# Two graph layers on one Trainium2 core: deeper rings, one copy out of PSUM and loops over four pairs in the edge stages

## The chip, the cores and the metric

The kernel runs on one core of a Trainium2 chip. The metric is the device time of one execution in microseconds (us). The engines are named as in the profile: PE (TensorE, matrix products; PEld is its weight load), DVE (VectorE), ACT (ScalarE), POOL (GpSimd) and SP (SyncE, which only issues transfers here). L468 is line 468 of the kernel.

## What is computed

Two message-passing layers over a graph of 100,000 nodes (160 features each: 64 scalars and 32 vectors of 3) and 25,000 edges, each followed by a layer norm. Cut to its core, and with the names of the first layer:

```python
w   = relu(edge_feature @ W_fc1) @ W_fc2              # weights of each edge (224; 192 in layer two, with silu)
xs  = (s @ W_nl0)[dst];  xv = (v @ W_nl1)[dst]        # gathered features of the edge's source
tp  = concat(w0*xs, w3*dot(xv, sh1), w1*xs (x) sh1, w2*xv, w4*cross(xv, sh1))
agg = segment_sum(tp, src, num_segments=N)            # scatter-add over the edges
x   = layernorm(x + gate(agg @ W_out + x @ W_skip))
```

The second layer has the same form with other weights, without the cross product, and with cosine and sine factors in its node part.

## The kernel before

There are four stages in a row: edges of layer one, nodes of layer one, edges of layer two, nodes of layer two. An edge stage handles 98 pairs of tiles of 128 edges (`PAIRS`), a node stage 196 groups of 512 nodes.

In an edge stage each engine runs its own function (`sync_edges`, `pool_edges`, `pe_edges`, `act_edges`, `dve_edges`) over turns. In turn s an engine does parts of different pairs: `s.plus(1)` is the pair after the turn's own. `run_turns` writes the first and the last turns out and puts the rest in a hardware loop whose body holds two turns. Semaphores carry the order between engines.

One pair passes as follows. SP loads the gather indices (`gidx`), the hidden input (`hid`), the keys (`kcol`, `krow`) and the geometry (`geom`). POOL gathers 128 rows twice (L453), three turns ahead. PE brings hidden values and features up (L656 to L659), ACT copies them (L769 to L776), PE multiplies them with the weights into one PSUM region `pWX` (L625, L626): the edge weights W and the features X, side by side. ACT copies X to SBUF (`xs`, L745); DVE multiplies W, which it reads from PSUM, with X (L896 to L909 in layer one, L913 to L922 in layer two). PE must not write the next pair into `pWX` before DVE has finished the products (`products_ready`, L622). PE transposes the products (L635), ACT copies them (L751, L753), PE multiplies with the output weights (L667 to L670), and DVE makes the message (L928, L932). Rows of one key within a pair are summed by a product with a matrix of equal keys (L645 to L647), and ACT copies the sums to `acc` (L761). DVE computes at which row each sum is to be added (`sidx`, L879). POOL adds them to the table `sums` in DRAM by two indirect DMAs (L468), which is called the scatter here.

`sidx` and `acc` have two buffers. DVE at L878 and ACT at L760 wait until the scatter of two pairs back has landed. POOL itself waits before each scatter until the scatter of the pair before has landed (L464), since both may add to the same row.

In layer one SP also fills the table of layer two with zeros: 92 transfers (L347), 90 of them in the loop, one a turn, issued at the start of SP's turn, that is behind the geometry load of the turn before, which waits for DVE's message (L378). Two more stand behind the loop.

Of the kernel before, what the change touches and what calls it, by code (L numbers as in the profile page):

```python
# [18 lines left out]
P = 128  # L19
N_NODES, N_EDGES = 100000, 25000  # L20
S, V = 64, 32
V3 = 3 * V
D = S + V3
# [31 lines left out]
class Turn:  # L55
# [57 lines left out]

def build_gnn(nc, t_in, out):
# [12 lines left out]
    with ctx:  # L127
# [56 lines left out]
        def edge_layer(k):  # L184
# [164 lines left out]
        def sync_edges(sp, L):  # L349
# [3 lines left out]
            def turn(s):  # L353
                if L.k == 0 and not isinstance(s.i, int):
                    zero_part(sp, 1, s.n - 4)
                if L.k == 0 and isinstance(s.i, int) and -4 < s.n < 0:
                    zero_part(sp, 0, ZERO_DMAS[0] + s.n)
                t = s.plus(4)
                if t.exists:
                    b = t.slot(2)  # L360
                    if t.back(2):
                        sp.wait_ge(L.gathered[b], 32 * t.round)
                    sp.dma_start(L.gidx[b][:, :], L.gather_key[:, bass.ds(2 * t.n, 2)]).then_inc(L.gidx_loaded[b], 16)
# [17 lines left out]

            run_turns(sp, PAIRS, 2, 4, 1, turn)

# [58 lines left out]
        def pool_edges(pool, L):  # L442
            def turn(s):
                t = s.plus(3)
                if t.exists:
                    b = t.slot(2)
                    if t.back(2):
                        pool.wait_ge(L.features_up, t.n - 1)
                        if L.k == 1:
                            pool.wait_ge(L.lhs_ready, t.n - 1)  # L450
                    wait_apart(pool, L.gidx_loaded[b], 16 * (t.round + 1))
                    for a in range(2):
                        nc.gpsimd.indirect_dma_start(  # L453
                            L.got[b][:, a, S:S + ROW], None, L.rows, bass.IndirectOffsetOnAxis(ap=L.gidx[b][:, a:a + 1], axis=0)
                        ).then_inc(L.gathered[b], 16)
                t = s.plus(-1)
                if t.exists:
                    b = t.slot(2)
                    pool.wait_ge(L.acc_ready, t.n + 1)
                    pool.wait_ge(L.sidx_ready, t.n + 1)  # L460
                    if t.back(1):

                        u = t.plus(-1)
                        wait_apart(pool, L.scattered[u.slot(2)], 32 * (u.round + 1))  # L464
                    else:
                        pool.wait_ge(L.zeroed, 16 * L.zero_dmas)
                    for a in range(2):
                        nc.gpsimd.indirect_dma_start(  # L468
                            L.sums, bass.IndirectOffsetOnAxis(ap=L.sidx[b][:, a:a + 1], axis=0), L.acc[b][:, a, :], None,
                            bounds_check=TABLE - 1, oob_is_err=True, compute_op=ALU.add,  # L470
                        ).then_inc(L.scattered[b], 16)

            run_turns(pool, PAIRS, 2, 4, 1, turn)

# [134 lines left out]
        def pe_edges(pe, L):  # L609
# [7 lines left out]
            def turn(s):  # L617
                t = s.plus(1)
                if t.exists:
                    pe.wait_ge(L.lhs_ready, t.n + 1)  # L620
                    if t.back(1):
                        pe.wait_ge(L.products_ready, t.n)  # L622
                    for a in range(2):
# [26 lines left out]
                if t.exists:  # L650
                    b = t.slot(2)
                    if t.back(1):
                        pe.wait_ge(L.lhs_ready, t.n)
                    pe.wait_ge(L.gathered[b], 32 * (t.round + 1))
                    wait_apart(pe, L.hidden_loaded[b], 16 * (t.round + 1))
                    mm(pH[0:S, :], fc1[:, :], L.hid[b][:, :], start=True, stop=True)  # L656
# [16 lines left out]

            run_turns(pe, PAIRS, 2, 4, 1, turn)

# [57 lines left out]
        def act_edges(act, L):  # L733
            X = pWX[:, :, L.w:L.w + L.x]
            PT = pPT[:, 0:2 * 512].rearrange("p (a n e) -> p a (n e)", a=2, e=TILE)
# [3 lines left out]
            def turn(s):  # L739
                t = s.plus(1)  # L740
                if t.exists:
                    act.wait_ge(L.wx_done, t.n + 1)
                    if t.back(1):
                        act.wait_ge(L.products_ready, t.n)
                    copy(L.xs[:, :, :], X, cp).then_inc(L.x_ready, 1)  # L745
                t = s
# [9 lines left out]
                if t.exists:  # L756
                    b = t.slot(2)
# [19 lines left out]

            run_turns(act, PAIRS, 2, 4, 1, turn)

# [58 lines left out]
        def dve_edges(dve, L):  # L838
            v = nc.vector
            W = pWX[:, :, 0:L.w]  # L840
            M = pM[:, 0:448].rearrange("p (a w) -> p a w", a=2)
# [11 lines left out]
            def turn(s):  # L853
                t = s
                if t.exists:
                    b = t.slot(2)
                    dve.wait_ge(L.keys_loaded[b], 32 * (t.round + 1))
                    v.tensor_copy(L.key[:, :], L.kcol[b][:, :]).then_inc(L.key_ready, 1)
# [17 lines left out]
                    dve.wait_ge(L.move_ready, t.n + 1)  # L876
                    if t.back(2):
                        dve.wait_ge(L.scattered[b], 32 * t.round)  # L878
                    v.tensor_tensor(L.sidx[b][:, :], L.move[:, :], L.key[:, :], ALU.add).then_inc(L.sidx_ready, 1)  # L879
                t = s.plus(1)  # L880
                if t.exists:
                    b = t.slot(2)
                    dve.wait_ge(L.geom_loaded[b], 16 * (t.round + 1))
                    if L.k == 1:
# [5 lines left out]
                    if t.back(1):  # L890
                        dve.wait_ge(L.pt_done, t.n)
                    xs = L.xs[:, :, 0:S]
                    g = L.geom[b] if L.k == 0 else L.geo_s[b]
                    if L.k == 0:
                        xv = L.xs[:, :, S:S + 160].rearrange("p a (m c) -> p a m c", c=5)
                        v.tensor_tensor(vec3(L.t0[:, :, :]), xv[:, :, :, 0:3], geo(g, 0), ALU.mult).then_inc(L.t0_ready, 1)  # L896
# [14 lines left out]
                    else:  # L911
                        xv = vec3(L.xs[:, :, S:D])
                        v.tensor_tensor(vec3(L.t0[:, :, :]), xv, geo(g, 1), ALU.mult).then_inc(L.t0_ready, 1)  # L913
# [19 lines left out]

            run_turns(dve, PAIRS, 2, 4, 1, turn)

# [198 lines left out]
```

## Time and profile before

| what | value |
|---|---|
| median of 3 runs | 3306.19 us (3304.86 to 3306.92) |
| profiled execution, own time | 3309.78 us |
| its span in the profile | 3308.0 us |
| busy share over the span | PE 73%, DVE 69%, ACT 52%, POOL 69% |
| first scatter of layer one to last | 211.64 to 976.20 us |
| first scatter of layer two to last | 1736.69 to 2370.01 us |
| mean DMA rate | 196 GB/s |

The profile is of one execution. The busy share is the time in which an engine worked; waits of an engine that is not the slowest cost nothing. The two edge stages take some 1400 us together.

### The profile page before, as it was taken

The page shows a single profiled execution, that of the slowest core. Times are in us where ns is not written, and L with a number is a line of the kernel's source. Part 1 is how long each engine was busy: PE and PEld are TensorE (multiplying, and loading weights), DVE is VectorE, ACT ScalarE, POOL GpSimd, SP SyncE. Part 2 cuts the span into 40 slices and gives each one's busy share as a digit, 9 for nine tenths or more (in the row PEclk, how much of TensorE's full clock was granted, in tenths as well). Part 3 has the DMA queues.
Part 4 walks back from the last instruction along what each step waited for, and adds up shares of the span by engine and source line. Part 5 has one row for each costly group of instructions (what it writes and reads, how often), then busy time and mean ns, then how long its engine had stood idle before and what let it go on. Part 6 is the DMA issues. An engine that isn't in the chain of part 4 may idle for free.

```text
span 3308.0 us, 73516 instructions
## 1 busy us (share of the span) xinstructions
PE 2413.5 (73%) x16284; PEld 2127.5 (64%) x16284; DVE 2292.8 (69%) x9814; ACT 1726.4 (52%) x3939; POOL 2291.5 (69%) x3542
## 2 busy tenths in 40 slices
PE   0068888888878778777868778777777777777775
PEld 0046666666657777777756666666576676766675
DVE  0046666666548999999976666666477777777777
ACT  0023333333328888888864444444255555555555
POOL 4046666666657777777768788788577777777776
PEclk9999999999989999999989999999888888888888
DMA  9967777777768888888845555555566666666664
GB/s 393 430 208 166 162 162 155 165 158 164 157 143 290 289 288 292 287 288 292 287 160 72 74 74 72 72 73 72 115 204 210 212 215 208 209 209 211 215 209 166
DMA packets 386775, 647.23 MB, mean 196 GB/s; under 512 B 124352, under 2 KB 213808, under 8 KB 382640
## 3 DMA queue, kind: packets, MB, share of 16 engines
q1 hardware_dynamic: 311472, 579.01, 53.7%
q0 software_dynamic: 75264, 67.79, 15.5%
q8 instruction: 14, 0.23, 0.0%
q14 instruction: 25, 0.20, 0.0%
HBM read 338.68 MB, written 307.92 MB: 195 GB/s over the span
## 4 chain that ended last, share of the span: by engine, by line
POOL 25%; issue 23%; DMA 17%; DVE 13%; PE 7%; ACT 5%; SPq 4%; POOLq 3%; another core or an unknown queue 1%; DVEq 1%; ACTq 0%
DMA sums<-acc,sidx 13%; POOL node_rstd L485 6%; DVE node_stats L942 4%; POOL sums L468 3%; SPq L347 3%; DVE node_t L1002 3%; POOL angle_part L537 2%; POOL got L453 2%; PE wide L625 2%; DMA gidx<-in_dst_cols 2%; ACT node_res L808 2%; POOL angle_rest L538 2%; POOL node_varp L481 1%; PE wide L635 1%
## 5 line engine op out<-in xcount | busy, mean ns | idle before, releaser
L707 PE MATMUL bank<-w_skip_s,node_xT 128*128 128x96 f32 x3136 | 673.6, 299 | 386.4 <-ACT node_xT L800 376.5
L468 POOL DMA_INDIRECT sums<-acc,sidx x392 | 634.6, 1619 | 283.1 <-issue 100.1
L707 PEld LDWEIGHTS bank<-w_skip_s,node_xT 128*128 128x128 f32 x3136 | 519.1, 208 | 464.6 <-ACT node_xT L800 444.8
L808 ACT ACTIVATE node_res<-node_y,node_shift,node_rstd 128x160 f32<-128x160 f32 x1568 | 683.5, 509 | 7.8 <-POOL node_shift L490 6.3
L708 PE MATMUL bank<-w_skip_v,node_xT 128*128 128x96 f32 x3136 | 648.9, 291 | 0.0
L708 PEld LDWEIGHTS bank<-w_skip_v,node_xT 128*128 128x128 f32 x3136 | 519.0, 208 | 0.0
L485 POOL TENSOR_TENSOR node_rstd<-node_varp,minus_half 128x4 f32<-128x4 f32 x392 | 441.9, 1127 | 53.7 <-DVE node_varp L973 31.1
L625 PE MATMUL wide<-w_fc_in_s,hsT 128*128 128x288 f32 (+1 forms) x784 | 277.1, 436 | 253.3 <-DVE prod L909 125.8
L745 ACT ACTIVATE xs<-wide 128x448 f32<-128x448 f32 (+1 forms) x196 | 96.1, 490 | 599.8 <-PE wide L626 599.8
L942 DVE BATCH_NORM_STATS2 node_stats<-node_y 128x6 f32<-128x160 f32 x1568 | 389.4, 308 | 27.6 <-POOL node_y L508 27.5
L1023 DVE SCALAR_TENSOR_TENSOR node_y<-bank,by_cos,node_x 128x160 f32<-128x160 f32 x784 | 243.3, 372 | 236.1 <-ACT node_res L808 209.9
L800 ACT ACTIVATE node_xT<-wide 128x1024 f32<-128x1024 f32 x392 | 393.4, 1004 | 16.4 <-PE wide L697 16.4
L696 PE MATMUL wide<-ident,node_x 128*128 128x128 f32 x1568 | 399.3, 290 | 0.0
L697 PE MATMUL wide<-ident,node_x 128*128 128x128 f32 x1568 | 399.2, 290 | 0.0
L453 POOL DMA_INDIRECT got<-in_x_rows,gidx x196 | 200.3, 1022 | 210.9 <-DMA gidx<-in_dst_cols 150.9
L879 DVE TENSOR_TENSOR sidx<-move,key 128x2 int32<-128x2 f32 x196 | 31.4, 160 | 426.5 <-DMA sums<-acc,sidx 426.5
L625 PEld LDWEIGHTS wide<-w_fc_in_s,hsT 128*128 128x128 f32 x784 | 126.6, 197 | 295.5 <-DVE prod L909 117.8
L508 POOL TENSOR_TENSOR node_y<-node_y,node_x 128x640 f32<-128x640 f32 x196 | 284.9, 1454 | 11.7 <-ACT node_y L793 10.0
L656 PE MATMUL bank<-hid,w_fc 64*64 64x256 f32 (+1 forms) x392 | 128.6, 408 | 210.6 <-DMA got<-in_x_rows,gidx 189.5
L453 POOL DMA_INDIRECT got<-x_rows,gidx x196 | 197.8, 1009 | 77.4 <-issue 66.5
L696 PEld LDWEIGHTS wide<-ident,node_x 128*128 128x128 f32 x1568 | 250.1, 159 | 0.8 <-issue 0.8
L1030 DVE SCALAR_TENSOR_TENSOR node_y<-node_sums,by_sin,node_y 128x160 f32<-128x160 f32 x784 | 245.7, 374 | 0.0
(113 smaller groups left out, 5466.9 us busy)
## 6 DMA issues: line engine op xcount, KB each, us to landing
sums<-zeros SPq DMA_DIRECT2D x32, 2376.0 KB, 54.6
node_sums<-sums SPq DMA_DIRECT2D x196, 384.0 KB, 4.9
sums<-zeros SPq DMA_DIRECT2D x92, 693.0 KB, 4.1
node_x<-in_x_rows SPq DMA_DIRECT2D x196, 322.0 KB, 4.5
x_rows<-node_res SPq DMA_DIRECT2D x196, 322.0 KB, 3.3
node_x<-x_rows SPq DMA_DIRECT2D x196, 322.0 KB, 3.6
node_sums<-sums SPq DMA_DIRECT2D x196, 322.0 KB, 4.0
out_rows<-node_res SPq DMA_DIRECT2D x196, 320.0 KB, 2.3
```

What stands on the lines that cost most here:

```text
L453: nc.gpsimd.indirect_dma_start(L.got[b][:, a, S:S + ROW], None, L.rows, bass.IndirectOffsetOnAxis(ap=L.gidx[b][:, a:a + 1], axis=0)).then_ ...
L468: nc.gpsimd.indirect_dma_start(L.sums, bass.IndirectOffsetOnAxis(ap=L.sidx[b][:, a:a + 1], axis=0), L.acc[b][:, a, :], None, bounds_check= ...
L485: gp.tensor_tensor(node_rstd[b][:, :], node_varp[b][:, :], minus_half[:, 0:J], ALU.pow).then_inc(L.rstd_ready, 1)
L508: gp.tensor_tensor(node_y[b][:, :, :], node_y[b][:, :, :], L.x[b8][:, :, 0:D], ALU.add).then_inc(L.y_ready, 1)
L625: mm(pWX[:, a, 0:end], L.hsT[:, e], fc2_in_s[:, :], start=True, stop=True)
L696: nc.tensor.transpose(xt[:, j * P:(j + 1) * P], L.x[b8][:, j, 0:P], ident[:, :])
L697: last = nc.tensor.transpose(xt[:, (J + j) * P:(J + j + 1) * P], L.x[b8][:, j, D - P:D], ident[:, :])
L707: mm(o[:, 0:96], node_xT[b][:, 0, j, :], ws[:, :], start=True, stop=True)
L708: last = mm(o[:, so:so + V3], node_xT[b][:, 1, j, :], wv[:, :], start=True, stop=True)
L800: f(node_xT[b][:, :, :, :].rearrange("p h n e -> p (h n e)"), xt_psum[b][:, :], ACT.Copy).then_inc(L.xt_ready, 1)
L808: last = f(L.res[b4][:, j, 0:D], node_y[b4][:, j, :], ACT.Identity, bias=node_shift[b][:, j:j + 1], scale=node_rstd[b][:, j:j + 1])
L942: last = nc.vector.bn_stats(node_stats[:, j, :], node_y[t.slot(HALF_RING)][:, j, :])
```

## The change

Four things change, all in the edge stages.

- `sidx` and `acc` get four buffers (`OUT_RING`). DVE and ACT wait for the scatter of four pairs back. The semaphores `scattered` stay two, by even and odd pair, and so does POOL's wait for the pair before.
- ACT copies W and X together from `pWX` to SBUF, into `wx`, which has two buffers. DVE reads both from there. PE waits for that copy (`x_ready`) and not for DVE's products; ACT waits for the products of two pairs back.
- The loops hold four turns (`TURN`). `run_turns` writes the first twelve turns out instead of eight, and at the end seven instead of five. The method `use` gives how often a buffer of a ring has been used.
- The zero fill of the second table is cut into 84 transfers instead of 92, one in each looped turn, and none is left behind the loop.

```diff
-LOOPED = (PAIRS - 4) // 2 * 2 - 4
+TURN = OUT_RING = 4
+LOOPED = (PAIRS - 4) // TURN * TURN - 8
...
+    def use(self, ring):
+
+        return self.unroll // ring * self.i + self.offset // ring
...
-    first = unroll * -(-4 // unroll)
+    first = unroll * -(-5 // unroll)
...
-            L.xs = sb(n("xs"), [P, 2, L.x])
+            L.wx = [sb(n("wx%d" % b), [P, 2, L.w + L.x]) for b in range(2)]
...
-            L.sidx = [sb(n("sidx%d" % b), [P, 2], i32) for b in range(2)]
-            L.acc = [sb(n("acc%d" % b), [P, 2, L.out]) for b in range(2)]
+            L.sidx = [sb(n("sidx%d" % b), [P, 2], i32) for b in range(OUT_RING)]
+            L.acc = [sb(n("acc%d" % b), [P, 2, L.out]) for b in range(OUT_RING)]
...
                 if L.k == 0 and not isinstance(s.i, int):
-                    zero_part(sp, 1, s.n - 4)
+                    zero_part(sp, 1, s.n - 8)
...
# pool_edges
-                        wait_apart(pool, L.scattered[u.slot(2)], 32 * (u.round + 1))
+                        wait_apart(pool, L.scattered[u.slot(2)], 32 * (u.use(2) + 1))
...
# pe_edges
-                        pe.wait_ge(L.products_ready, t.n)
+                        pe.wait_ge(L.x_ready, t.n)
...
# act_edges
-            X = pWX[:, :, L.w:L.w + L.x]
+            WX = pWX[:, :, 0:L.w + L.x]
...
-                    if t.back(1):
-                        act.wait_ge(L.products_ready, t.n)
-                    copy(L.xs[:, :, :], X, cp).then_inc(L.x_ready, 1)
+                    if t.back(2):
+                        act.wait_ge(L.products_ready, t.n - 1)
+                    copy(L.wx[t.slot(2)][:, :, :], WX, cp).then_inc(L.x_ready, 1)
...
-                    if t.back(2):
-                        act.wait_ge(L.scattered[b], 32 * t.round)
+                    if t.back(OUT_RING):
+                        u = t.plus(-OUT_RING)
+                        act.wait_ge(L.scattered[u.slot(2)], 32 * (u.use(2) + 1))
...
# dve_edges
-                    if t.back(2):
-                        dve.wait_ge(L.scattered[b], 32 * t.round)
-                    v.tensor_tensor(L.sidx[b][:, :], L.move[:, :], L.key[:, :], ALU.add).then_inc(L.sidx_ready, 1)
+                    o = t.slot(OUT_RING)
+                    if t.back(OUT_RING):
+                        u = t.plus(-OUT_RING)
+                        dve.wait_ge(L.scattered[u.slot(2)], 32 * (u.use(2) + 1))
+                    v.tensor_tensor(L.sidx[o][:, :], L.move[:, :], L.key[:, :], ALU.add).then_inc(L.sidx_ready, 1)
...
+                    W, X = L.wx[b][:, :, 0:L.w], L.wx[b][:, :, L.w:L.w + L.x]
+                    xs = X[:, :, 0:S]
...
# all five engines
-            run_turns(dve, PAIRS, 2, 4, 1, turn)
+            run_turns(dve, PAIRS, TURN, 4, 1, turn)
```

## Rows read from the trace of the kernel before

**Rows 1.** Stage table, first edge stage: us, busy us, clock, DMA share, GB/s.
```profile
211.60:976.20 764.60, 630.14 (x3645) 526.13 (x3643) 468.07 (x2012) 289.78 (x669) 508.29 (x380) 0.93 0.71 156
```

**Rows 2.** List of waits, 200 to 950 us: total us, times, longest.
```profile
DVE sidx L879 <- DMA sums<-acc,sidx: 229.5, 93, 4.0
PE wide L625 <- DVE prod L909: 125.4, 64, 3.4
```

**Rows 3.** Order of time on POOL, stage one: start, us, instruction, idle before and releaser.
```profile
211.64 1.65 POOL L468 DMA_INDIRECT sums<-acc,sidx  x1 [3.87 <-ACT acc L761]
...
274.99 1.78 POOL L468 DMA_INDIRECT sums<-acc,sidx  x1 [1.74 <-DVE sidx L879]
...
503.48 1.62 POOL L468 DMA_INDIRECT sums<-acc,sidx  x1 [2.19 <-ACT acc L761]
505.41 1.58 POOL L468 DMA_INDIRECT sums<-acc,sidx  x1 [0.30 <-issue]
...
508.62 1.00 POOL L453 DMA_INDIRECT got<-in_x_rows,gidx  x1 [0.30 <-issue]
511.32 1.78 POOL L468 DMA_INDIRECT sums<-acc,sidx  x1 [1.71 <-DVE sidx L879]
513.41 1.57 POOL L468 DMA_INDIRECT sums<-acc,sidx  x1 [0.30 <-issue]
...
519.87 1.62 POOL L468 DMA_INDIRECT sums<-acc,sidx  x1 [2.20 <-ACT acc L761]
...
941.15 1.78 POOL L468 DMA_INDIRECT sums<-acc,sidx  x1 [1.88 <-DVE sidx L879]
...
976.20 1.55 POOL L468 DMA_INDIRECT sums<-acc,sidx  x1 [2.78 <-DMA sums<-acc,sidx]
```

**Rows 4.** Order of time on SP's queue and DVE in the same stretch.
```profile
506.28 0.36 SPq L347 DMA_DIRECT2D sums<-zeros  x1
...
510.44 0.16 DVE L879 TENSOR_TENSOR sidx<-move,key 128x2 int32<-128x2 f32 x1 [3.36 <-DMA sums<-acc,sidx]
...
511.26 0.35 DVE L898 TENSOR_TENSOR t<-xs,geom 128x192 f32<-128x192 f32 x1
...
515.01 0.36 SPq L347 DMA_DIRECT2D sums<-zeros  x1
...
517.12 0.16 DVE L879 TENSOR_TENSOR sidx<-move,key 128x2 int32<-128x2 f32 x1 [1.64 <-DMA sums<-acc,sidx]
```

**Rows 5.** DMA issues, 400 to 900 us: count, KB each, us to landing.
```profile
sums<-zeros SPq DMA_DIRECT2D x63, 693.0 KB, 4.1
```

**Rows 6.** Order of time on POOL, second edge stage.
```profile
1736.69 1.63 POOL L468 DMA_INDIRECT sums<-acc,sidx  x1 [1.24 <-ACT acc L761]
...
2029.17 1.62 POOL L468 DMA_INDIRECT sums<-acc,sidx  x1 [0.30 <-issue]
...
2035.62 1.62 POOL L468 DMA_INDIRECT sums<-acc,sidx  x1 [0.30 <-issue]
...
2370.01 1.56 POOL L468 DMA_INDIRECT sums<-acc,sidx  x1 [2.77 <-DMA sums<-acc,sidx]
```

**Rows 7.** Order of time on PE, stage one.
```profile
501.82 0.64 PE L656 MATMUL bank<-hid,w_fc 64*64 64x256 f32 x2
...
504.30 0.33 PEld L625 LDWEIGHTS wide<-w_fc_in_s,hsT 128*128 128x128 f32 x2
...
509.94 0.52 PE L670 MATMUL bank<-w_out_dc,pT 128*128 128x192 f32 x2
```

**Rows 8.** Groups of instructions, 300 to 900 us: busy us, mean ns, idle before.
```profile
L745 ACT ACTIVATE xs<-wide 128x448 f32<-128x448 f32 x76 | 41.3, 544 | 281.8 <-PE wide L626 281.8
L879 DVE TENSOR_TENSOR sidx<-move,key 128x2 int32<-128x2 f32 x76 | 12.2, 160 | 187.7 <-DMA sums<-acc,sidx 187.7
```

**Rows 9.** Order of time at the start of the second edge stage.
```profile
1713.94 0.99 POOL L453 DMA_INDIRECT got<-x_rows,gidx  x1 [0.30 <-issue]
...
1716.69 1.11 PE L656 MATMUL bank<-hid,w_fc 8*64 8x256 f32 x2 [21.11 <-DMA got<-x_rows,gidx]
```

More of the change, by code:

```diff
@@ L361, in turn @@
                     if t.back(2):
-                        sp.wait_ge(L.gathered[b], 32 * t.round)
+                        sp.wait_ge(L.gathered[b], 32 * t.use(2))
                     sp.dma_start(L.gidx[b][:, :], L.gather_key[:, bass.ds(2 * t.n, 2)]).then_inc(L.gidx_loaded[b], 16)
@@ L380, in turn @@
                                  L.geo_dram[:, bass.ds(2 * L.geo * t.n, 2 * L.geo)]).then_inc(L.geom_loaded[b], 16)
-            run_turns(sp, PAIRS, 2, 4, 1, turn)
+            run_turns(sp, PAIRS, TURN, 4, 1, turn)
         def sync_nodes(sp, L):
@@ L450, in turn @@
                             pool.wait_ge(L.lhs_ready, t.n - 1)
-                    wait_apart(pool, L.gidx_loaded[b], 16 * (t.round + 1))
+                    wait_apart(pool, L.gidx_loaded[b], 16 * (t.use(2) + 1))
                     for a in range(2):
@@ L457, in turn @@
                 if t.exists:
-                    b = t.slot(2)
+                    b = t.slot(OUT_RING)
                     pool.wait_ge(L.acc_ready, t.n + 1)
@@ L470, in turn @@
                             bounds_check=TABLE - 1, oob_is_err=True, compute_op=ALU.add,
-                        ).then_inc(L.scattered[b], 16)
-            run_turns(pool, PAIRS, 2, 4, 1, turn)
+                        ).then_inc(L.scattered[t.slot(2)], 16)
+            run_turns(pool, PAIRS, TURN, 4, 1, turn)
         def pool_rstd(pool, L, t):
@@ L653, in turn @@
                         pe.wait_ge(L.lhs_ready, t.n)
-                    pe.wait_ge(L.gathered[b], 32 * (t.round + 1))
-                    wait_apart(pe, L.hidden_loaded[b], 16 * (t.round + 1))
+                    pe.wait_ge(L.gathered[b], 32 * (t.use(2) + 1))
+                    wait_apart(pe, L.hidden_loaded[b], 16 * (t.use(2) + 1))
                     mm(pH[0:S, :], fc1[:, :], L.hid[b][:, :], start=True, stop=True)
@@ L672, in turn @@
                     last.then_inc(L.m_done, 1)
-            run_turns(pe, PAIRS, 2, 4, 1, turn)
+            run_turns(pe, PAIRS, TURN, 4, 1, turn)
         xt_psum = [wide[0], wide[1]]
@@ L756, in turn @@
                 if t.exists:
-                    b = t.slot(2)
+                    b = t.slot(OUT_RING)
                     act.wait_ge(L.c_done, t.n + 1)
-                    if t.back(2):
-                        act.wait_ge(L.scattered[b], 32 * t.round)
+                    if t.back(OUT_RING):
+                        u = t.plus(-OUT_RING)
+                        act.wait_ge(L.scattered[u.slot(2)], 32 * (u.use(2) + 1))
                     copy(L.acc[b][:, :, :].rearrange("p a w -> p (a w)"), pC[:, 0:2 * L.out], cp).then_inc(L.acc_ready, 1)
@@ L776, in turn @@
                     copy(L.xvT[:, :, :].rearrange("p a e -> p (a e)"), pXT[0:V3, 2 * TILE:4 * TILE], cp).then_inc(L.lhs_ready, 1)
-            run_turns(act, PAIRS, 2, 4, 1, turn)
+            run_turns(act, PAIRS, TURN, 4, 1, turn)
         def act_nodes(act, L):
@@ L839, in dve_edges @@
             v = nc.vector
-            W = pWX[:, :, 0:L.w]
             M = pM[:, 0:448].rearrange("p (a w) -> p a w", a=2)
@@ L856, in turn @@
                     b = t.slot(2)
-                    dve.wait_ge(L.keys_loaded[b], 32 * (t.round + 1))
+                    dve.wait_ge(L.keys_loaded[b], 32 * (t.use(2) + 1))
                     v.tensor_copy(L.key[:, :], L.kcol[b][:, :]).then_inc(L.key_ready, 1)
@@ L882, in turn @@
                     b = t.slot(2)
-                    dve.wait_ge(L.geom_loaded[b], 16 * (t.round + 1))
+                    dve.wait_ge(L.geom_loaded[b], 16 * (t.use(2) + 1))
                     if L.k == 1:
@@ L911, in turn @@
                     else:
-                        xv = vec3(L.xs[:, :, S:D])
+                        xv = vec3(X[:, :, S:D])
                         v.tensor_tensor(vec3(L.t0[:, :, :]), xv, geo(g, 1), ALU.mult).then_inc(L.t0_ready, 1)
```

3 lines of the change are left out of this document (1 added, 2 removed).

## The prediction

> **What bounds it now.** I read the table by stages first: in the first edge stage TensorE (PE) is busy 82%, VectorE (DVE) 61% and GpSimd (POOL) 66% of 764.6 us, and the DMA engines 71% [rows 1]. Nobody is full, so a chain of waits sets the pace. The list of waits names it: DVE stands at the scatter index (L879) until an earlier scatter has landed, and PE stands at L625 until the products of L909, which follow L879 on DVE, are there [rows 2].
>
> POOL's order of time gives the period. Pair 8 starts its scatter at 274.99 and pair 92 at 941.15: 666.16 / 84 = 7.93 us a pair. From pair 0 (211.64) to pair 97 (976.20) it is 764.56 us, which leaves 98.4 us to the other 13 periods [rows 3]. A scatter is two instructions. The second of one pair, at 505.41, has landed when DVE goes on at 510.44: L = 5.03 us. POOL starts the next at 511.32, 0.88 us later. The second of that pair (513.41) has landed by 517.12: L = 3.71. But POOL does not go on until 519.87, released by the summed rows (ACT, L761), 9.4 us after DVE's release at 510.44 [rows 3, 4]. So there are two loops. One is through POOL: first instruction, second, landing, next pair: 1.93 + L + 0.88 = 2.81 + L. One is through DVE, PE and ACT and back to POOL, closed by the two buffers of `sidx`.
>
> What makes L long is the zero fill of the second table (L347). Issued 0.87 us after the second scatter instruction (506.28), L is 5.03; issued 1.60 us after it (515.01), when that instruction of 1.57 us is over, L is 3.71 [rows 3, 4]. A fill of 693 KB takes 4.1 us to land [rows 5], so 506.28 + 4.1 = 510.38: the scatter lands with the fill.
>
> The second edge stage has no fill. Its period is (2370.01 - 1736.69) / 97 = 6.53 us, and a pair without a wait takes 2035.62 - 2029.17 = 6.45 us: POOL issuing four indirect DMAs back to back [rows 6]. DVE's waits there lie beside that.
>
> **The change part by part.** *Four buffers of `sidx` and `acc`.* DVE and ACT then wait for the scatter of four pairs back, not two. The second loop above has twice the time and drops out in both stages. POOL's own wait for the scatter of the pair before stays (the rows of one key may come in two pairs), so 2.81 + L stays a bound of stage one, and 6.45 us of POOL issue is the other; clean, 2.81 + 3.71 = 6.5.
>
> *PE's next product waits for ACT's copy instead of DVE's products.* PE's turn without that wait runs from 504.30 to 510.46, 6.2 us with overlap [rows 7], under POOL's period. It comes next if POOL's loop is under that, which it is not. What is bound is the lead over POOL: PE's features (L656) need a gather that POOL issues three turns ahead.
>
> *One copy of 448 columns a tile instead of 224.* ACT's copy (L745) takes 544 ns [rows 8]; twice the columns cost between nothing and another 0.54 us. ACT waits 281.8 us of some 600 in front of that very copy, so it is hidden; DVE gets its input at most 0.54 us later, and DVE has now 187.7 us of slack that went into L879 in the same 600 us [rows 8]. Without this cover it would be 0.54 x 98 = 53 us a stage. DVE reads the same counts from SBUF as from PSUM; I cost that at nothing.
>
> *DVE's products now have both inputs in SBUF.* A scatter instruction that starts at 511.32 takes 1.78 us, while DVE began L898 (two SBUF inputs) at 511.26; the one at 503.48, beside no such operation, takes 1.62 [rows 3, 4]. So up to 0.16 us, at the start only. With four POOL instructions a pair the bounds are 0 and 0.64 us. DVE's products fill about a third of a period, and rarely for the whole wait; I take 0.1 us in stage one (inside its period below) and 0.05 net in stage two, where small gaps before POOL's scatters go as well. The Trainium skill ("SBUF - State Buffer", Who interferes with whom) says that a DVE instruction with two SBUF inputs contends with a GpSimd instruction that reads SBUF. The trace agrees with it at that start.
>
> *Loops over four pairs, fills.* Waits and counts change, not the DMAs. The fills are now 84 instead of 92, 9.5% larger, one a turn in turns 8 to 91. Both that stood behind the loop go.
>
> *The phase of fill and scatter.* This decides L, so I work it out. With DVE no longer released by a scatter, it follows the gather. The second gather starts 508.62 - 505.41 = 3.21 us after the second scatter instruction [rows 3]. PE's features began 2.75 us after such a start where it waited for the gather (1713.94 to 1716.69) [rows 9]. From features to the fill it is 506.28 - 501.82 = 4.46 us (features, L667 to L670, DVE's message, SP) [rows 4, 7]. So the fill is issued 10.4 us after a second scatter instruction. At a period of 6.9 that is 3.5 us after the next one: too late to hurt it. It lands at about 10.4 + 4.1 + 0.4 (larger; an estimate from rows 5) = 14.9, which is 1.1 us after the one behind that, before its 1.57 us of issue are over. L would be clean, and the period 6.5. But the fill meets the second gather, which delays it and so the next fill, by up to the 1.3 us that L now grows in a collision; with that L reaches some 4.1 to 4.5. I take a period of 6.9 us, with 6.5 and 7.5 as bounds. A longer period shifts the fill earlier against the scatter, so this holds itself.
>
> *Sum.* Stage one: 84 x (7.93 - 6.9) = 86.5 us less; the 13 other periods, now without fills at either end, 98.4 - 13 x 6.5 = 14, of which I take 10. Stage two: 97 x 0.05 = 5 us more. Node stages: nothing touched. 91.5 us off the profiled execution of 3309.8 gives 3218; the median stands 3.6 us below it: 3215 us.
>
> **Rivals.** A. *POOL's issue is the bound at once* (fill and scatter never meet): 84 x (7.93 - 6.5) = 120, +14, stage two -3: 137 us off, 3169. For it: the clean L in every second pair. Against: the DMA engines would be busy 0.71 x 7.89 = 5.6 us in 6.5 [rows 1, 3], too full for no meeting.
>
> B. *They still meet in every second pair*: period (6.5 + 7.9) / 2 = 7.2 and more, up to 7.5: 61 to 36 us off, 10 for the ends, 5 back: 3240 to 3265. For it: that is the pattern today. Against: what made the pattern, DVE's release by the scatter, is gone.
>
> C. *They meet in every pair*, the other side. Place: the second scatter instruction, with a fill issued within 1.57 us of it. L = 5.5 gives 8.3: 84 x 0.37 = 31 us more; 5 for stage two; 3342. It decides from a mean L of 5.12 on. Against: at such a period the fill is issued 10.4 - 8.3 = 2.1 us after it, later than the 1.60 us at which it does no harm today.
>
> D. *DVE's two SBUF inputs delay every POOL start*, the page's rule as it would be felt here. All four starts: 0.64 x 97 = 62 us more in stage two. In stage one POOL's issue grows to 6.45 + 0.64 = 7.1: 84 x 0.83 = 70 off, and 10. Together 18 off, 3288. Against: of the starts shown, only the one at 511.32 has it. What I named of the Trainium skill above is this mechanism.
>
> E. *It does nothing that can be measured*: POOL's wait for the pair before takes over at once with L as now, 2.81 + 5.1 = 7.9. Against: L is 3.71 in half the pairs, and there the loop through DVE sets the time.
>
> **How the numbers follow.** Forecast (period 6.7 to 7.2) 0.45, A 0.20, B 0.17, C 0.07, D 0.05, E 0.06. A measurement here tells about 0.2% (7 us) from no change. Faster: the forecast, A, B, D = 0.87; same 0.06; slower 0.07. The range reaches over A (3169) and B (3265) and leaves out C, D, E and the tails. The forecast's own range, periods 6.7 to 7.2, is 3198 to 3240.
>
> **What would show it.** The wait of L879 for a scatter gone or near it in both stages; PE's at L625 for L909 too; POOL's scatters preceded by gaps that end with the scatter before, not with ACT or DVE; the stage from 764.6 to near 670 us; L mostly 3.7 to 4.5, with fills issued 2 us or more after the second scatter instruction; stage two within 10 us of 633; scatter instructions of 1.78 us there where all are 1.62 now. Wrong, if fills come within 1.57 us after scatters, if PE's turn grows over 6.9 us, or if all four POOL starts are late.

## The result, and the profile after

The changed kernel takes 3338.97 us (median of 4 runs, 3336.62 to 3341.9) against 3305.6 us for the kernel before in the same comparison: ratio 1.0096, 95% interval 1.0084 to 1.0108. It is slower by 1.0%. The forecast was 3215 us, faster, with a range from 3168 to 3268.

First the stages. The first and the last scatter of each edge stage, in POOL's order of time of the kernel after (start, us, instruction, idle before and its releaser):

```profile
211.93 2.13 POOL L473 DMA_INDIRECT sums<-acc,sidx  x1 [3.10 <-ACT acc L767]
...
943.77 1.55 POOL L473 DMA_INDIRECT sums<-acc,sidx  x1 [2.83 <-DMA sums<-acc,sidx]
...
1703.97 1.69 POOL L473 DMA_INDIRECT sums<-acc,sidx  x1 [1.85 <-ACT acc L767]
...
2396.24 1.56 POOL L473 DMA_INDIRECT sums<-acc,sidx  x1 [2.79 <-DMA sums<-acc,sidx]
```

Stage one went from 764.6 to 731.8 us, 32.8 less. Stage two went from 633.3 [rows 6] to 692.3 us, 59.0 more. The rest of the span added 2.7 (3336.9 - 3308.0 = 28.9 in all). So the change did gain in stage one, a third of the 96.5 us that were forecast, and lost nearly twice that in stage two, where 5 us were expected.

The stage table of the kernel after has these rows for the two (us, busy us of PE, PEld, DVE, ACT, POOL, granted clock of PE, DMA share, GB/s); the first answers to [rows 1]:

```profile
211.90:943.80 731.90, 626.12 (x3645) 535.01 (x3643) 471.26 (x2012) 313.87 (x669) 517.38 (x381) 0.90 0.73 163
1704.00:2396.20 692.20, 540.76 (x3065) 450.56 (x3063) 422.86 (x2013) 278.51 (x668) 504.48 (x380) 0.92 0.47 65
```

POOL is busy 504 of 692 us in stage two, so it is waiting where it was issuing without a gap. POOL's waits in stage two of the kernel after, 1750 to 2350 us (the kernel before has no wait for a scatter there):

```profile
POOL sums L473 <- DMA sums<-acc,sidx: 40.7, 37, 2.2
...
POOL sums L473 <- ACT acc L767: 25.4, 26, 1.3
```

The list of waits of the kernel after, 250 to 950 us, answers to [rows 2]:

```profile
DVE outer L936 <- PE bank L675: 153.5, 84, 5.7
...
POOL sums L473 <- DMA sums<-acc,sidx: 77.8, 47, 3.2
...
PE bank L661 <- DMA got<-in_x_rows,gidx: 35.8, 16, 3.5
...
POOL sums L473 <- ACT acc L767: 18.3, 13, 2.8
```

The two waits of [rows 2] are gone, DVE at the scatter index and PE at the products. DVE now follows PE, PE's features follow the gather, and POOL waits mostly for its own last scatter. The change does what it says.

What it did to stage two is seen in one stretch. In the kernel before the second scatter instruction of a pair starts at 2031.10 and SP issues the next load of the key row (`krow`, 128 KB) at 2033.37, which is 2.27 us later:

```profile
2031.10 1.58 POOL L468 DMA_INDIRECT sums<-acc,sidx  x1 [0.30 <-issue]
...
2033.37 0.37 SPq L376 DMA_DIRECT2D krow<-in_dst_rows  x1
```

The same two instructions in the kernel after, from POOL's and SP's order of time:

```profile
2023.25 1.57 POOL L473 DMA_INDIRECT sums<-acc,sidx  x1 [0.30 <-PE bank L664]
...
2026.46 1.00 POOL L458 DMA_INDIRECT got<-x_rows,gidx  x1 [0.30 <-issue]
...
2029.33 0.33 SPq L368 DMA_DIRECT2D gidx<-in_src_cols  x1
...
2030.43 1.58 POOL L473 DMA_INDIRECT sums<-acc,sidx  x1 [0.32 <-issue]
2030.67 0.40 SPq L381 DMA_DIRECT2D krow<-in_dst_rows  x1
...
2035.60 1.78 POOL L473 DMA_INDIRECT sums<-acc,sidx  x1 [0.92 <-ACT acc L767]
2037.68 1.58 POOL L473 DMA_INDIRECT sums<-acc,sidx  x1 [0.30 <-issue]
2038.24 0.33 SPq L381 DMA_DIRECT2D krow<-in_dst_rows  x1
...
2042.90 1.62 POOL L473 DMA_INDIRECT sums<-acc,sidx  x1 [1.00 <-DMA sums<-acc,sidx]
```

The load now comes 0.24 and 0.56 us after the second scatter instruction, inside its 1.58 us. From 2030.43 to POOL's next pair at 2035.60 it is 5.17 us; less the 0.88 us that POOL takes to go on [rows 3, 4], L is 4.3. In [rows 6] a pair takes 6.45 us in all, which leaves at most 3.64 for it. At 2035.60 the row names ACT as the releaser, but that copy ended only 0.34 us before, less than the 0.88 us that POOL takes to go on. By the trace's semaphore updates the scatter landed at 2034.63, 0.97 us before, and in 96 of the 97 gaps of stage two POOL starts the next pair 0.86 to 1.05 us after its last scatter has landed. So it is the scatter that sets the pace there, and not PE at its lower clock (0.92).

Why the key load moved is seen in SP's own waits, 1750 to 2350 us, of the kernel before (first row) and after:

```profile
SPq L379 <- DVE msg L932: 346.1, 92, 6.3
```

```profile
SPq L368 <- DMA got<-x_rows,gidx: 222.6, 81, 4.1
SPq L384 <- DVE msg L940: 153.5, 84, 3.6
```

SP issues in one order: `geom`, `gidx`, `hid`, `kcol`, `krow`. Before, it stood only at `geom`, for DVE's message, and the rest of the turn followed at once. Now DVE is early, and SP stands a second time at `gidx`, whose buffer is free only when POOL's gather has landed. In the rows above the gather starts 3.21 us after a second scatter instruction (2023.25), `gidx` follows 2.87 us later and `krow` another 1.34: together 7.42 us, against 7.18 to the next second scatter instruction. The key load now follows POOL's own gather and falls on POOL's own scatter.

In the fills of stage one the phase wanders. SP's queue, kernel after:

```profile
498.52 0.33 SPq L381 DMA_DIRECT2D krow<-in_src_rows  x1
...
501.10 0.36 SPq L352 DMA_DIRECT2D sums<-zeros  x1
...
513.02 0.36 SPq L352 DMA_DIRECT2D sums<-zeros  x1
...
519.43 0.36 SPq L352 DMA_DIRECT2D sums<-zeros  x1
```

and POOL in the same stretch:

```profile
498.42 1.64 POOL L473 DMA_INDIRECT sums<-acc,sidx  x1 [0.30 <-issue]
...
503.72 1.62 POOL L473 DMA_INDIRECT sums<-acc,sidx  x1 [1.03 <-DMA sums<-acc,sidx]
505.65 1.58 POOL L473 DMA_INDIRECT sums<-acc,sidx  x1 [0.30 <-issue]
...
510.36 1.62 POOL L473 DMA_INDIRECT sums<-acc,sidx  x1 [0.51 <-issue]
512.28 1.58 POOL L473 DMA_INDIRECT sums<-acc,sidx  x1 [0.30 <-issue]
...
518.32 1.62 POOL L473 DMA_INDIRECT sums<-acc,sidx  x1 [1.81 <-DMA sums<-acc,sidx]
520.24 1.58 POOL L473 DMA_INDIRECT sums<-acc,sidx  x1 [0.31 <-issue]
...
526.37 1.62 POOL L473 DMA_INDIRECT sums<-acc,sidx  x1 [1.74 <-DVE sidx L886]
```

With a fill 2.7 us after the second instruction (501.10 against 498.42) L is 4.4, and here too a key load comes 0.10 us after it (498.52), as in stage two; with no fill and the key load 2.4 us after (505.65) L is 3.8 and POOL goes on nearly at its own pace; with one 0.74 us after (513.02) L is 5.2; and with one issued 0.81 us *ahead* of it (519.43) L is 5.25 as well. (The row at 526.37 names DVE, whose `sidx` ended 0.14 us before it; by the semaphore updates the last scatter landed 0.96 us before it.) The period over pairs 8 to 92 is 7.62 us, against 7.93 before and 6.9 forecast.

### The profile page after: what moved, and what is told of

The parts are those of the page before. It is cut to its first block, busy times and chain, and to the rows that moved or that the text cites. A ratio compares the mean times of both kernels' runs of the same rounds, so it can differ in the third digit from the quotient of the medians.

```text
span 3336.9 us, 72268 instructions
## 1 busy us (share of the span) xinstructions
PE 2459.7 (74%) x16284; PEld 2185.5 (65%) x16284; DVE 2299.1 (69%) x9814; ACT 1765.9 (53%) x3939; POOL 2306.3 (69%) x3542
## 3 DMA queue, kind: packets, MB, share of 16 engines
q1 hardware_dynamic: 310320, 579.01, 52.8%
## 4 chain that ended last, share of the span: by engine, by line
POOL 27%; issue 24%; PE 14%; DMA 12%; DVE 9%; ACT 4%; SPq 4%; POOLq 3%; another core or an unknown queue 1%; DVEq 1%; ACTq 0%
DMA sums<-acc,sidx 8%; POOL node_rstd L490 6%; POOL sums L473 5%; DVE node_stats L950 4%; POOL got L458 4%; SPq L352 3%; DVE node_t L1010 3%; PE wide L630 2%; POOL angle_part L542 2%; ACT node_res L814 2%; POOL angle_rest L543 2%; PE bank L661 2%; PE bank L675 2%; DMA got<-in_x_rows,gidx 2%
## 5 line engine op out<-in xcount | busy, mean ns | idle before, releaser
L473 POOL DMA_INDIRECT sums<-acc,sidx x392 | 645.0, 1645 | 294.4 <-DMA sums<-acc,sidx 131.6
L701 PE MATMUL wide<-ident,node_x 128*128 128x128 f32 x1568 | 404.5, 293 | 0.3 <-DMA node_x<-in_x_rows 0.3
L702 PE MATMUL wide<-ident,node_x 128*128 128x128 f32 x1568 | 404.3, 293 | 0.0
L750 ACT ACTIVATE wx<-wide 128x896 f32<-128x896 f32 (+1 forms) x196 | 164.2, 838 | 433.3 <-PE wide L631 433.3
L661 PEld LDWEIGHTS bank<-hid,w_fc 64*64 64x64 f32 (+1 forms) x392 | 38.6, 137 | 478.2 <-issue 457.3
L630 PE MATMUL wide<-w_fc_in_s,hsT 128*128 128x288 f32 (+1 forms) x784 | 285.1, 448 | 16.2 <-ACT xvT L782 8.5
L701 PEld LDWEIGHTS wide<-ident,node_x 128*128 128x128 f32 x1568 | 252.5, 161 | 1.0 <-DMA node_x<-in_x_rows 0.7
L702 PEld LDWEIGHTS wide<-ident,node_x 128*128 128x128 f32 x1568 | 240.5, 153 | 0.6 <-issue 0.6
```

The lines of the kernel that those rows point to most:

```text
L473: nc.gpsimd.indirect_dma_start(L.sums, bass.IndirectOffsetOnAxis(ap=L.sidx[b][:, a:a + 1], axis=0), L.acc[b][:, a, :], None, bounds_check= ...
L630: mm(pWX[:, a, 0:end], L.hsT[:, e], fc2_in_s[:, :], start=True, stop=True)
L701: nc.tensor.transpose(xt[:, j * P:(j + 1) * P], L.x[b8][:, j, 0:P], ident[:, :])
L702: last = nc.tensor.transpose(xt[:, (J + j) * P:(J + j + 1) * P], L.x[b8][:, j, D - P:D], ident[:, :])
```

## The experiments

Stage one and two stand for the time from the first to the last scatter in the run's profile. All comparisons by ratio are with the kernel before, run beside it on the same chip. "Key load" is the median time by which SP's `krow` is issued after the second scatter instruction of a pair in stage two, "gap" the median time from that instruction to POOL's next pair, less 0.88 us; 3.64 of it is POOL's own work. Both are taken over the pairs away from the ends. A negative key load comes ahead of that instruction: the -1.9 of e9 to e11 are 4.6 to 4.9 us behind the one before, and the 4.08 of e4 is 2.4 ahead of the next.

Each stage time is from one profile, and the runs were on several chips. The kernel before took 3305.6 us beside the kernel after, 3320.5 beside e1 to e4, 3298.8 beside e5 to e8, 3297.4 beside e9 to e11 and 3310.8 beside e12. So stage times of different chips can differ by some us that the change has no part in; the ratios do not have this fault.

| run | stage one | stage two | key load | gap | ratio (95%) |
|---|---|---|---|---|---|
| before | 764.6 | 633.3 | 2.55 | 3.64 | 1 |
| after | 731.8 | 692.3 | 0.41 | 4.33 | 1.0096 (1.0084 to 1.0108) |
| e1_ring2 | 770.5 | 639.5 | 2.28 | 3.64 | 1.0016 (1.0000 to 1.0031) |
| e2_nocopy | 729.8 | 700.0 | 0.29 | 4.47 | 1.0083 (1.0060 to 1.0107) |
| e3_loop4 | 806.2 | 633.3 | 2.34 | 3.65 | 1.0100 (1.0082 to 1.0118) |
| e4_keys_late | 732.4 | 633.9 | 4.08 | 3.68 | 0.9888 (0.9869 to 0.9908) |
| e5_fill_keys_late | 704.2 | 629.9 | 4.02 | 3.66 | 0.9825 (0.9799 to 0.9850) |
| e6_fills_behind | 730.4 | 690.9 | 0.34 | 4.34 | one run, 3452.1 us |
| e7_loop4_small_fills | 782.9 | 631.4 | 2.30 | 3.64 | one run, 3324.4 us |
| e8_double_keys | 729.8 | 766.4 | -0.45 | 5.50 | one run, 3406.8 us |
| e9_geom_first | 708.2 | 642.4 | -1.9 | 3.73 | 0.9899 (0.9882 to 0.9915) |
| e10_geom_first_nocopy | 694.3 | 642.3 | -1.9 | 3.65 | 0.9845 (0.9829 to 0.9862) |
| e11_no_fill_keys_late | 659.2 | 642.8 | -1.9 | 3.71 | one run, 3333.5 us |
| e12_late_nocopy | 706.5 | 627.4 | 4.04 | 3.64 | 0.9805 (0.9784 to 0.9826) |

**e1_ring2**: the changed kernel with two buffers.

```diff
-TURN = OUT_RING = 4
+TURN, OUT_RING = 4, 2
```

> The changed kernel with two buffers of sidx and acc instead of four (copy of weights and loops of four stay). Phase theory: in the changed kernel SP's key load (krow) is issued 0.4 us after the second scatter instruction where it was 2.6 us, since DVE no longer waits for a scatter; the scatter then lands 0.7 us later and POOL waits for it. With two buffers DVE is released by the scatter again, so stage two goes back from 692 us to 633 to 640, and stage one, with PE free of the products, lies between 700 and 765. Port theory (DVE's two SBUF inputs delay POOL): stage two stays at 685 to 695.

Stage two went back to 639.5 us and stage one lost its gain (770.5, 5 us over the interval I gave). The buffers are what costs in stage two and what gains in stage one.

**e2_nocopy**: the changed kernel without the common copy.

```diff
-            L.wx = [sb(n("wx%d" % b), [P, 2, L.w + L.x]) for b in range(2)]
+            L.xs = sb(n("xs"), [P, 2, L.x])
...
-                        pe.wait_ge(L.x_ready, t.n)
+                        pe.wait_ge(L.products_ready, t.n)
...
-                    copy(L.wx[t.slot(2)][:, :, :], WX, cp).then_inc(L.x_ready, 1)
+                    copy(L.xs[:, :, :], X, cp).then_inc(L.x_ready, 1)
...
-                    W, X = L.wx[b][:, :, 0:L.w], L.wx[b][:, :, L.w:L.w + L.x]
+                    W, X = pWX[:, :, 0:L.w], L.xs[:, :, :]
```

> The changed kernel with DVE reading the weights from PSUM again, ACT copying the features alone and PE waiting for the products (four buffers and loops of four stay). Phase theory: stage two stays within 10 us of 692, the key load still within 1 us of the second scatter instruction. Port theory: stage two back to 633 to 640, since the products have one SBUF input again. Theory of the longer copy (ACT late): the same, back to 633 to 640.

Stage two is 700.0 us, so neither DVE's two SBUF inputs nor ACT's longer copy makes the loss. SP's and POOL's order of time in stage two of this run, with the key load 0.09 us ahead of the second scatter instruction:

```profile
2035.17 0.37 SPq L381 DMA_DIRECT2D krow<-in_dst_rows  x1
2035.26 1.58 POOL L473 DMA_INDIRECT sums<-acc,sidx  x1 [0.31 <-PE bank L664]
...
2040.27 1.62 POOL L473 DMA_INDIRECT sums<-acc,sidx  x1 [0.75 <-ACT acc L767]
```

**e3_loop4**: the kernel before with loops of four and the 84 fills alone, that is the edits of e1 and e2 together.

> The kernel before with loops of four pairs and 84 larger fills alone. Phase and port theory: stage two 633 +- 4 us, total within 10 us of 3306. Theory that the longer loop bodies cost (fetching instructions, branches): a good part of the 33 us that the change lost, 3315 or more, and stage two over 640.

Stage two is 633.3 us, as before. Stage one is 806.2 us, 41.6 more than on the chip of the first profile, where I expected a total within 10 us of the kernel before. On one chip the total is 32.3 us more (3352.8 against 3320.5): the loops and the fills by themselves cost as much as the whole change lost. The four runs with loops of four make a table of two by two. In stage one the buffers save 76.4 us without the copy (806.2 to 729.8) and 38.7 with it (770.5 to 731.8); the copy saves 35.7 with two buffers and nothing with four. In stage two the buffers cost 66.7 and 52.8 us. The values with both buffers and copy are from another chip than the other three; by the ratios the four buffers gain 0.2% without the copy and cost 0.8% with it.

**e4_keys_late**: one more wait on SP of the changed kernel, ahead of the key loads.

```diff
+                    if t.back(4):
+                        u = t.plus(-4)
+                        wait_apart(sp, L.scattered[u.slot(2)], 32 * (u.use(2) + 1))
                     if t.back(2):
                         sp.wait_ge(L.same_ready, t.n - 1)
```

> The changed kernel with one more wait on SP: before the key loads of a turn it waits until the scatter in flight has landed. Phase theory: key loads 4 us after the second scatter instruction, the scatter lands after 3.6 to 3.7 us as before, stage two 633 to 640; stage one open, as the fill behind it moves too (720 to 770). Port theory and theory of the longer copy: stage two stays at 685 or more.

Stage two is 633.9 us and the kernel is 1.1% faster than before. In stage two the key load is now issued 4.06 us after the second scatter instruction, and POOL issues without a gap but for its own 0.30:

```profile
2032.35 1.59 POOL L476 DMA_INDIRECT sums<-acc,sidx  x1 [0.30 <-issue]
...
2036.41 0.37 SPq L384 DMA_DIRECT2D krow<-in_dst_rows  x1
2036.92 1.63 POOL L476 DMA_INDIRECT sums<-acc,sidx  x1 [0.30 <-issue]
```

One wait on SP's queue bought back the loss of stage two. Stage one, with its key loads late too but the fills 1.1 us ahead of the scatter, stayed at 732.4 us.

**e5_fill_keys_late**: the same wait, and the fill behind it instead of at the start of the turn.

```diff
-                if L.k == 0 and not isinstance(s.i, int):
-                    zero_part(sp, 1, s.n - 8)
...
+                    if t.back(4):
+                        u = t.plus(-4)
+                        wait_apart(sp, L.scattered[u.slot(2)], 32 * (u.use(2) + 1))
+                    if L.k == 0 and not isinstance(s.i, int):
+                        zero_part(sp, 1, s.n - 8)
                     if t.back(2):
                         sp.wait_ge(L.same_ready, t.n - 1)
```

> The changed kernel with the wait for the landed scatter ahead of the fill and the key loads of SP's turn. Phase theory: the fill is issued some 4 us after the second scatter instruction and lands 4 to 4.5 us later, before the next pair's second instruction has run its 1.6 us; stage one goes from 732 to between 650 and 700 us, stage two stays at 634; total 1.5 to 3% under the kernel before. Rival (the DMA engines are too full for any place of the fill, or TensorE's turn is next): stage one stays over 715 us.

Stage one is 704.2 us, 4 us outside the interval, the total within it. The longest wait is a new one; the top of the list of waits of this run, 250 to 900 us:

```profile
DVE t L907 <- DMA geom<-unit_rows: 206.5, 88, 4.0
```

**e6_fills_behind**: all 84 fills behind the loop of the first edge stage, in the changed kernel.

```diff
-                if L.k == 0 and not isinstance(s.i, int):
-                    zero_part(sp, 1, s.n - 8)
...
-            for i in range(LOOPED, ZERO_DMAS[1]):
+            for i in range(0, ZERO_DMAS[1]):
```

> The changed kernel with all 84 fills behind the first edge stage's loop. Phase theory: without the fill stage one is like stage two, its key loads next to the scatter: 7.0 to 7.3 us a pair, 690 to 710 us. If the fill alone set the time, stage one comes to the bound of POOL's issue, 6.5 us a pair or 635 us.

The period of pairs 8 to 92 is 7.39 us, where it is 7.62 with the fills. That is over the 7.0 to 7.3 I expected, and the stage's 730.4 us are over the 690 to 710. So the fill, on which my whole estimate of stage one rested, is worth 0.23 us a pair as long as the key loads are not held back. The stage's time hardly shows that, since its other 13 periods took 109.9 us here and 91.5 in the kernel after. The last five make the difference (51.4 us against 32.6): the fills behind SP's loop start before the last pairs have scattered, 28 of them by 944.02, and a scatter that meets them makes POOL wait for 9 us:

```profile
905.65 20.57 SPq L352 DMA_DIRECT2D sums<-zeros  x17
...
919.04 1.55 POOL L471 DMA_INDIRECT sums<-acc,sidx  x1 [9.45 <-DMA sums<-acc,sidx]
```

The whole kernel takes 3452 us, because the fills now stand in front of the nodes of layer one.

A second thing shows in this run: the scatter instructions are longer. The groups of instructions on POOL, 300 to 900 us, of this run (first row) and of the kernel after (second):

```profile
L471 POOL DMA_INDIRECT sums<-acc,sidx x163 | 285.7, 1753 | 100.0 <-issue 36.1 <-DMA sums<-acc,sidx 24.9 <-ACT acc L765 23.1
```

```profile
L473 POOL DMA_INDIRECT sums<-acc,sidx x158 | 264.2, 1672 | 127.7 <-DMA sums<-acc,sidx 64.2 <-issue 33.2 <-ACT acc L767 15.5
```

One of them in order of time of e6, with the products that DVE makes beside its start:

```profile
605.82 0.42 DVE L909 TENSOR_TENSOR prod<-wx 128x256 f32<-128x256 f32 x1
...
606.16 0.35 DVE L911 TENSOR_TENSOR prod<-wx 128x192 f32<-128x192 f32 x1
606.21 2.16 POOL L471 DMA_INDIRECT sums<-acc,sidx  x1 [0.30 <-issue]
```

**e7_loop4_small_fills**: e3 with 92 fills, 84 in the loop and 8 behind it.

```diff
-ZERO_DMAS = (chunks(TABLE * OUT0 // P, 1, ZERO_W), chunks(TABLE * OUT1 // P, LOOPED, ZERO_W))
+ZERO_DMAS = (chunks(TABLE * OUT0 // P, 1, ZERO_W), chunks(TABLE * OUT1 // P, 90, ZERO_W))
```

> Loops of four alone (as in the run before of that kind, stage one 806 us) with the fills cut into 92 as in the kernel before, 84 of them in the loop and 8 behind it. If the size of the fill made the 42 us, stage one goes back to 765 to 775 us. If it is the end of SP's loop body, which delays a fill by 0.3 us once in four turns instead of once in two, stage one stays at 795 to 810.

782.9 us lies between: 23.3 us less than e3, 18.3 more than the kernel before. But e3 ran on another chip; by the totals, each against the kernel before on its own chip, e3 is 32.3 us over it and this single run 25.6. So the size of the fill is worth between 7 and 23 us. The explanation for what stayed, that SP's end of the loop body delayed every second fill out of harm's way and now delays one in four, agrees with this but was not isolated.

**e8_double_keys**: the key row loaded twice, the second time into a buffer that nobody reads.

```diff
+                    sp.dma_start(L.krow2[b][:, :], L.key_rows[bass.ds(t.n, 1), :].to_broadcast((P, 2 * TILE))).then_inc(L.keys_loaded[b], 16)
...
-                    dve.wait_ge(L.keys_loaded[b], 32 * (t.use(2) + 1))
+                    dve.wait_ge(L.keys_loaded[b], 48 * (t.use(2) + 1))
```

> The changed kernel with the key row load of each pair issued twice, the second time into a buffer that nobody reads. Phase theory: the traffic beside the scatter doubles, so stage two grows from 692 us by another 20 to 70. Theory in which the loads are bystanders: 692 +- 5 us.

Stage two grew by 74.1 us to 766.4, 4 over the interval. In its order of time the two loads frame the start of the second scatter instruction, and from there to the next pair it is 6.86 us, which makes L 6.0:

```profile
2040.04 0.38 SPq L382 DMA_DIRECT2D krow<-in_dst_rows  x1
2040.52 0.38 SPq L383 DMA_DIRECT2D krowb<-in_dst_rows  x1
2040.53 1.58 POOL L475 DMA_INDIRECT sums<-acc,sidx  x1 [0.30 <-issue]
...
2047.39 1.62 POOL L475 DMA_INDIRECT sums<-acc,sidx  x1 [2.65 <-DMA sums<-acc,sidx]
```

The load is doubled in stage one too, which stayed at 729.8 us; there the key loads lie mostly clear of the second scatter instruction (2.7 us behind it in the median, 1 of 94 within 1 us). More traffic costs only where it meets the scatter.

**e9_geom_first**: e5 with the geometry load moved ahead of the new wait, so that SP's turn is `gidx`, `hid`, `geom`, wait, fill, keys.

> As the run with fill and key loads behind the landed scatter, but the geometry load of the turn goes ahead of that wait. There DVE waited 206 us of 700 for the geometry, which came late behind the new wait and the fill. Phase theory: that wait goes; stage one from 704 to between 650 and 690 us, with the fill still 4 us behind the second scatter instruction; stage two stays at 630 to 635. Rival (POOL's instructions, slowed by DVE's two SBUF inputs, and full DMA engines are what is left): stage one 695 to 705.

708.2 us, not 650 to 690. DVE's wait for the geometry fell from 192.9 to 37.7 us (250 to 850 us in both), and the period stayed where it was, 7.37 us against 7.35: that wait had not set the pace. The mean of the second scatter instruction rose to 1.77 us (1.60 in e5) while that of the first fell to 1.67 (1.81 in e5). In stage two the key loads came within 1 us of the second scatter instruction in 20 of 95 pairs (in none of e5), and the stage took 642.4 us, not 630 to 635.

**e10_geom_first_nocopy**: e9 without the copy (the edit of e2).

> The same, with DVE reading the weights from PSUM and PE waiting for the products again. Port theory for what is left: the scatter instructions of stage one come down to 1.62 and 1.58 us on average, and stage one is 10 to 25 us shorter than with the copy. Rival (PE's release by the copy is worth more): 10 to 30 us longer than with the copy, since PE's turn then holds DVE's products.

As expected of the port: the second scatter instruction takes 1.58 us again and stage one is 13.9 us shorter. The groups on POOL, 300 to 900 us, of e9 (first row) and of e10:

```profile
L476 POOL DMA_INDIRECT sums<-acc,sidx x164 | 281.4, 1716 | 104.3 <-issue 37.3 <-DMA sums<-acc,sidx 27.6 <-DVE sidx L889 19.4
```

```profile
L476 POOL DMA_INDIRECT sums<-acc,sidx x168 | 272.4, 1622 | 115.1 <-DMA sums<-acc,sidx 33.1 <-issue 28.4 <-DVE sidx L889 24.0
```

**e11_no_fill_keys_late**: e9 with all fills behind the stage.

> As e9, with all fills behind the first edge stage. Phase theory: neither fill nor key loads beside the scatter, so stage one is at the bound of POOL's issue, 6.45 to 6.6 us a pair, 635 to 645 us, where without fills but with the key loads beside the scatter it was 7.39. Port theory: the scatter instructions stay 0.1 to 0.3 us longer, 6.7 to 6.9 us a pair.

The period of pairs 8 to 92 is 6.57 us, where it is 7.39 with the key loads beside the scatter (e6) and 7.37 with the fills (e9). The stage took 659.2 us and not 635 to 645: as in e6, the fills behind the loop met the last five pairs (52.0 us, 32.4 in e9). With neither fill nor key load near the scatter, stage one comes within 0.12 us of POOL's issue, 6.45.

**e12_late_nocopy**: e5 without the copy.

> The run with fill and key loads behind the landed scatter (geometry load last, as there), with DVE reading the weights from PSUM and PE waiting for the products. If the port theory holds for what the copy costs, the second scatter instruction of stage one takes 1.58 us and stage one is 10 to 20 us under the 704 us with the copy, the total near 0.978 of the kernel before. If PE's release by the copy is needed there, stage one is 5 us or more longer.

Stage one is 706.5 us, so there the copy makes no difference that these profiles, of two chips, show, and the 10 to 20 us did not come. With 1.95% less than the kernel before, its interval overlaps that of e5. Both beat the kernels before and after; e12 does it with less of the change.

## Why the prediction was wrong

*What bounds it now* held. Two loops, the one through DVE closed by two buffers, and L the size of it: the four buffers took DVE's and PE's waits away, and by e2 against e3 they alone are worth 76 us in stage one. DVE follows PE and the gather, as I had it. The forecast was 91.5 us less and the profile shows 28.9 more; of these 120.4 us, stage one makes 63.7 (96.5 forecast, 32.8 measured), stage two 54.0 and the rest of the span 2.7.

*Stage two, 97 x 0.05 = 5 us more.* This is the step that turned the sign: it measured 59. In the part on loops and fills I wrote that waits and counts change, "not the DMAs". But when DVE is no longer released by a scatter, SP, which stood for DVE's message, moves too, and its turn is then held by the landing of POOL's gather. I followed this for one transfer, the fill, because it was large, and not for the 128 KB of `krow`. It went from 2.55 us behind the second scatter instruction to 0.41, where the two meet. e1 (buffers back), e4 (loads held until the scatter has landed) and e8 (load doubled) show it from three sides. POOL had no slack: a gap of 3.64 us is filled by its own issue, so each tenth over that counts in 97 pairs, 97 x (4.33 - 3.64) = 67 us by the medians, 57 by the means (4.31 and 3.72), 59 measured. The Trainium skill ("DMA: Bandwidth & Descriptors", Issuing engines are not separate DMA queues) says that transfers of ScalarE, SyncE and GpSimd all run on the same 16 DMA engines and interleave there. These runs agree: a load on SP's queue lengthens a scatter on POOL's. Which part of the shared path it is, no run here parts.

*Stage one, period 6.9.* It measured 7.62, and in us this is the larger miss. The forecast laid the whole excess over 6.5 to the fill. Four runs part the two terms. With both it is 7.62 (the kernel after, the key load within 1 us of the second scatter instruction in 33 of 94 pairs), with the key loads alone 7.39 (e6, 85 of 94 pairs), with the fills alone 7.37 (e9), with neither 6.57 (e11). (e9 and e11 also load the geometry earlier, and ran on another chip.) So each of them alone makes 0.8 us, and both together 1.05, not 1.6: the fill cost more than I gave it even by itself, and the key loads, left out, would have cost as much. How much of the 1.05 is whose depends on which is taken away first; to take away one gives back about 0.25. Of the 0.8 between e6 and e11 a part is the port: the second scatter instruction takes 1.86 us on average in e6 and 1.66 in e11.

*The phase rule* was too kind. From two rows I took that a fill that lands before the second instruction's 1.57 us are over does no harm. A fill issued 0.81 us ahead of it gave L of 5.25, and e4, whose fills come 1.1 us ahead in the median, has a period of 7.66. That the period would hold itself near 6.9 by feedback was argued from this rule and is not borne out: against the nearest second scatter instruction the fills wander from 3.1 us ahead to 3.6 behind (10th and 90th percentile). Some come within 1.57 us after it (513.02), which the prediction named as a sign of being wrong.

*Loops and fills at nothing.* Wrong for the kernel with two buffers: e3 measured 32 us in all, and e7 gives 7 to 23 us to the larger fills. With four buffers I have no run with loops of two, so its share of the change as made stays open.

*DVE's two SBUF inputs* (rival D, and the 0.05). The bound of 0.16 us a start was too small: 2.16 us at 606.21 in e6 is 0.58 over 1.58, beside products that follow each other. In the change as made it is little in stage two (0.02 and 0.03 us on the two scatter instructions, 97 x 0.05 = 4 us) and e2 shows that it does not decide. That D's 62 us more for stage two stand near the measured 59 is chance. The Trainium skill ("SBUF — State Buffer", Who interferes with whom) says that a DVE instruction with two SBUF inputs contends with a GpSimd instruction that reads SBUF. e9 and e10 agree: the second scatter instruction takes 1.77 us on average with the copy and 1.58 without.

*Rival C* gives 3342, near the measured 3339, but by chance and not by its mechanism: it wanted a mean L over 5.12 in stage one, which is 7.62 - 2.81 = 4.8, and had stage two at 5 us. *Rivals A, B and E*: fill and scatter do meet; B's period for stage one, up to 7.5, is nearer to the measured 7.62 than the forecast's, but B too had stage two at 5 us; and the change moves both stages by more than the noise.

Open: whether `kcol` (1 KB) takes part beside `krow`, since both move together. The others do not seem to: in stage two of the kernel before `geom` comes 0.3 us behind the second scatter instruction, and in e4 `gidx` and `hid` come 0.4 and 0.9 us behind it (medians), and the gap is 3.64 and 3.68 us.

## What to carry to other kernels

When a wait goes, list every transfer that the freed engine held back, on all queues, find the wait that holds it next, and work out where it now falls beside the one transfer that sets the pace. If a serial chain of transfers is the bound, try holding the others back until its link has landed: here three lines on SP's queue turned a loss of 1.0% into a gain of 1.1%, and with the fill moved behind them 1.75%. Run such a change in parts, since here one part gained 76 us in one stage and cost 67 in the next.

## What the runs showed of the hardware

- An indirect scatter-add of 256 rows lands within 3.6 to 3.7 us of the start of its second instruction if no fill or key load is issued within 1.5 us of that start (at most 3.64 in stage two of the kernel before, 3.71 at 513.41 with a fill 1.60 us behind), after some 4.3 with a load of 128 KB issued 0.2 to 0.6 us after that start (kernel after, stage two), 6.0 with two of them (e8), and 5.2 with a fill of 759 KB from 0.8 us ahead of to 0.7 us behind it (kernel after, stage one). Behind a row of fills POOL waited 9.45 us for it (e6).
- A scatter instruction of 1.58 us took 2.16 when it started inside a row of DVE products with both inputs in SBUF (e6, 606.21). Its mean was 1.77 us with such products and 1.58 without (e9, e10).
- PE's granted clock fell from 0.93 to 0.90 in stage one and was 0.92 in stage two, where it had been 0.98 in a like stretch of the kernel before; PE waited for gathers 35.8 us in stage one (250 to 950 us) and 66.7 in stage two (1750 to 2350 us, none before). The lower clock did not set the pace: in 96 of 97 gaps of either stage POOL started within 1.05 us of its last scatter's landing.
